# Self-attention in a four-layer attention kernel: reciprocals and rounding factors for two heads at a time, transposes and value products one head later

## The diff under test

VectorE takes one reciprocal of two columns for every two heads, behind the maximum of the next even head, instead of one of one column for each head. GpSimd makes the factors of two heads in one instruction of two columns, with one drain, and then rounds the two heads one after the other. TensorE issues transposes of head h - 4 and value products of head h - 5 behind the scores of head h, one head later than before; VectorE's evacuations follow (head h - 4), and ScalarE's copy of the finished tile moves from behind head 3 to behind head 4.

```diff
+            def sa_factors(t, pair):
+
+                i = 2 * pair % SAB
+                pool.wait_ge(signal("sa_rec"), t * (H // 2) + pair + 1)
+                if not (isinstance(t, int) and t * H + 2 * pair < SAB):
+                    pool.wait_ge(signal("sa_tp"), t * H + 2 * pair - SAB + 2)
+                g.tensor_tensor(rfac[:, i:i + 2], rrec[:, i:i + 2], inv[:, 3:4].broadcast_to((P, 2)), ALU.mult)
+                g.drain()
+
             def sa_round(t, h):
                 i = h % SAB
-                k = t * H + h
-                pool.wait_ge(signal("sa_rec"), k + 1)
-                if not (isinstance(t, int) and k < SAB):
-                    pool.wait_ge(signal("sa_tp"), k - SAB + 1)
-                g.tensor_tensor(rfac[:, i:i + 1], rrec[:, i:i + 1], inv[:, 3:4], ALU.mult)
-                g.drain()
                 g.tensor_scalar(RN[:, i, :], EX[:, i, :], rfac[:, i:i + 1], HROUND, ALU.mult, ALU.add).then_inc(signal("sa_rn"), 1)
 
             def sa_tile(t, last):
                 for h in range(H):
+                    if h % 2 == 0:
+                        sa_factors(t, h // 2)
                     sa_round(t, h)
...
-                    if h >= 3:
-                        sa_transposes(t, h - 3)
+                    if h >= 4:
+                        sa_transposes(t, h - 4)
                     elif before is not None:
-                        sa_transposes(t - 1, h - 3 + H)
-                    if h >= 4:
-                        sa_values(b, t, h - 4)
+                        sa_transposes(t - 1, h - 4 + H)
+                    if h >= 5:
+                        sa_values(b, t, h - 5)
                     elif before is not None:
-                        sa_values(before, t - 1, h - 4 + H)
+                        sa_values(before, t - 1, h - 5 + H)
...
-            for h in range(H, H + 4):
-                if h < H + 3:
-                    sa_transposes(T - 1, h - 3)
-                sa_values(B - 1, T - 1, h - 4)
+            for h in range(H, H + 5):
+                if h < H + 4:
+                    sa_transposes(T - 1, h - 4)
+                sa_values(B - 1, T - 1, h - 5)
...
-                    if h == 4:
+                    if h == 5:
                         sa_output(t - 1)
...
-            def sa_reciprocal(t, h):
-                dve.wait_ge(signal("sa_exp"), t * H + h + 1)
-                v.reciprocal(rrec[:, h % SAB:h % SAB + 1], rsum[:, h % SAB:h % SAB + 1]).then_inc(signal("sa_rec"), 1)
+            def sa_reciprocals(t, pair):
+
+                i = 2 * pair % SAB
+                dve.wait_ge(signal("sa_exp"), t * H + 2 * pair + 2)
+                v.reciprocal(rrec[:, i:i + 2], rsum[:, i:i + 2]).then_inc(signal("sa_rec"), 1)
...
                     sa_max(t, h)
-                    if h >= 1:
-                        sa_reciprocal(t, h - 1)
+                    if h % 2 == 0:
+                        if h:
+                            sa_reciprocals(t, h // 2 - 1)
+                        elif not first:
+                            sa_reciprocals(t - 1, H // 2 - 1)
+                    if h >= 4:
+                        sa_evacuate(t, h - 4)
                     elif not first:
-                        sa_reciprocal(t - 1, H - 1)
-                    if h >= 3:
-                        sa_evacuate(t, h - 3)
-                    elif not first:
-                        sa_evacuate(t - 1, h - 3 + H)
+                        sa_evacuate(t - 1, h - 4 + H)
...
-            sa_reciprocal(T - 1, H - 1)
+            sa_reciprocals(T - 1, H // 2 - 1)
+            sa_evacuate(T - 1, H - 4)
             sa_evacuate(T - 1, H - 3)
```

## What the kernel has to compute

```python
def _fq(x, delta, zp, n_bits):
    xi = _round_ste(x / delta) + zp
    xq = jnp.clip(xi, 0.0, 2.0 ** n_bits - 1.0)
    return (xq - zp) * delta

def _attn(x, ctx, wq, wk, wv, wo, bo, dq, dk, dv, dw):
    ...
    sim = jnp.einsum('bhid,bhjd->bhij', _fq(q, dq, 128.0, 8), _fq(k, dk, 128.0, 8)) * SCALE
    attn = jax.nn.softmax(sim, axis=-1)
    out = jnp.einsum('bhij,bhjd->bhid', _fq(attn, dw, 0.0, 8), _fq(v, dv, 128.0, 8))
    out = out.transpose(0, 2, 1, 3).reshape(b, n, D)
    return out @ wo + bo
...
h1 = _ln(x, ln1_g, ln1_b)
x = _attn(h1, h1, a1_wq, a1_wk, a1_wv, a1_wo, a1_bo, d_q1, d_k1, d_v1, d_w1) + x
```

## Where the time went without the edit

| | |
|---|---|
| time, median of 3 runs | 1341.25 us (1338.56 to 1342.74) |
| time of the profiled execution | 1338.17 us |
| span of the profiled execution | 1336.5 us |
| granted TensorE clock, mean | 0.923 |
| busy in the span: TensorE matmul, VectorE, ScalarE, GpSimd | 79%, 72%, 58%, 46% |
| roundings of the self-attention (line 435) | 256 of 1.12 us, from 499.0 to 1003.8 us |
| row maxima of the self-attention (line 1347) | 256 of 1.217 us |

### Profiler output for the unedited kernel

The page is one execution under the profiler, slowest core; times in us unless marked ns, Lnnn a source line. Parts: engine busy times, 40 slices in busy tenths (PEclk is TensorE's granted clock), DMA queues, the critical chain, the costliest instruction groups (busy, mean ns, idle before and its releaser), DMA issues.

```text
span 1336.5 us, 27951 instructions
## 1 busy us (share of the span) xinstructions
PE 1057.3 (79%) x10135; PEld 735.7 (55%) x10135; DVE 962.9 (72%) x1582; ACT 770.1 (58%) x1496; POOL 609.4 (46%) x776
## 2 busy tenths in 40 slices
PE   5489988998999877777677777777765476699998
PEld 3377776785666544444455455454453345465565
DVE  3479999995122449999999999999994899522211
ACT  3367877765222348788888888888871465412110
POOL 2044444442000018888888888888861445400000
PEclk8799999999999989999989998998995677799999
DMA  4304001100000100000000000000000000000000
GB/s 128 67 9 144 19 20 62 49 2 1 0 0 0 63 1 1 2 0 0 0 0 0 1 1 0 0 0 0 0 0 0 0 1 1 0 0 16 16 16 16
DMA packets 28780, 21.43 MB, mean 16 GB/s; under 512 B 12899, under 2 KB 27173, under 8 KB 28453
## 3 DMA queue, kind: packets, MB, share of 16 engines
q1 hardware_dynamic: 28709, 20.43, 5.2%
HBM read 15.68 MB, written 4.19 MB: 15 GB/s over the span
## 4 chain that ended last, share of the span: by engine, by line
PE 36%; DVE 24%; issue 19%; POOLq 6%; POOL 6%; ACT 4%; SPq 2%; DVEq 1%; DMA 1%; ACTq 0%
PE MP L651 8%; DVE nmx L1347 8%; PE SP L802 8%; PE SP L672 4%; DVE sm L1140 4%; PE SP L721 4%; DVE mx L1125 3%; POOLq L434 3%; POOLq L393 3%; DVE E L1129 3%; POOL E L435 2%; DVE ET L1359 2%; PE SP L700 2%; POOL A L394 2%; SPq L298 1%
## 5 line engine op out<-in xcount | busy, mean ns | idle before, releaser
L1347 DVE TENSOR_REDUCE nmx<-SP 128x1 f32<-128x1024 f32 x256 | 311.5, 1217 | 13.7 <-PE SP L721 12.9
L1001 ACT ACTIVATE hT<-SP,nms,sim_scale 128x1024 f32<-128x1024 f32 x256 | 308.4, 1205 | 12.1
L435 POOL TENSOR_SCALAR E<-hT,rfac 128x1024 f16<-128x1024 f32 x256 | 286.7, 1120 | 44.8 <-issue 44.8
L721 PE MATMUL SP<-A,ET 128*128 128x512 bf16 x512 | 166.6, 410 | 96.2 <-ACT hT L1001 91.9
L391 POOL TENSOR_TENSOR E<-E,rec 128x1232 f32<-128x1232 f32 x64 | 143.9, 2249 | 214.1 <-DVE rec L1145 136.6
L731 PEld LDWEIGHTS TP<-ident,E 128*128 128x128 f16 x2048 | 139.2, 103 | 101.9 <-POOL E L435 65.1
L731 PE MATMUL TP<-ident,E 128*128 128x128 f16 x2048 | 169.3, 230 | 18.4 <-POOL E L435 17.7
L1359 DVE TENSOR_SCALAR ET<-TP 128x1024 bf16<-128x1024 f16 x256 | 173.7, 679 | 2.1 <-PE TP L731 1.8
L997 ACT ACTIVATE nms<-nmx,sim_scale 128x1 f32<-128x1 f32 x256 | 75.4, 294 | 83.8 <-DVE nmx L1347 83.0
L739 PE MATMUL MP<-V,ET 128*128 128x16 bf16 x2048 | 90.7, 171 | 31.4 <-DVE ET L1359 16.2
L802 PE MATMUL SP<-XT,big 128*128 128x512 f32 x256 | 110.6, 593 | 1.5 <-ACT XT L872 1.5
(11 more groups left out here) (189 smaller groups left out, 1744.6 us busy)
## 6 DMA issues: line engine op xcount, KB each, us to landing
X<-in_x SPq DMA_DIRECT2D x4, 512.0 KB, 5.4
big<-in_L_xattn_W SPq DMA_DIRECT2D x2, 1024.0 KB, 7.2
scratch<-AT SPq DMA_DIRECT2D x4, 512.0 KB, 2.7
A<-scratch SPq DMA_DIRECT2D x2, 1024.0 KB, 5.6
big<-in_L_xattn_ff_w SPq DMA_DIRECT2D x1, 2048.0 KB, 7.8
out<-X SPq DMA_DIRECT2D x4, 512.0 KB, 2.9
w_L_xattn_ff_w<-in_L_xattn_ff_w SPq DMA_DIRECT2D x1, 1024.0 KB, 10.4
hT<-in_L_xattn_Wk SPq DMA_DIRECT2D x3, 256.0 KB, 6.4
```

What stands on the lines that cost most here:

```text
L435: g.tensor_scalar(RN[:, i, :], EX[:, i, :], rfac[:, i:i + 1], HROUND, ALU.mult, ALU.add).then_inc(signal("sa_rn"), 1)
L721: mm = pe.matmul(SP[:, 2 * (h % 2) + c, :], QM[:, h, :], KT1[:, h // HH, b * S + c * 512:b * S + (c + 1) * 512], start=True, stop=True)
L1001: s.activation(EX[:, h % SAB, :], SP[:, 2 * (h % 2):2 * (h % 2) + 2, :].rearrange("p a n -> p (a n)"), ACT.Exp, bias=nms[:, h % 2:h % 2 + ...
L1347: v.tensor_reduce(nmx[:, h % 2:h % 2 + 1], SP[:, 2 * (h % 2):2 * (h % 2) + 2, :].rearrange("p a n -> p (a n)"), AX, ALU.max, negate=True). ...
```

## Expected

Self-attention was taken as limited by turns by GpSimd, VectorE's maximum and the score-buffer ring. Some 5 us plus 2 to 3 us, less 1 to 2 us for the drain, gave net about 6 us: 1335.5 us, range 1329 to 1341.

## Timing with the edit

About level: a run takes 0.31% more time than it did.

The changed kernel took 1347.67 us (1342.21 to 1353.13), the kernel before in the same comparison 1343.05 us (1338.56 to 1346.23): a ratio of 1.0031, 95% interval 1.0019 to 1.0042. It is slower by about 4 us, where 6 us less were forecast.

What follows compares the result with a forecast made beforehand.

Steps and rivals of the forecast that it cites:

- GpSimd sets the pace for a third of the pairs: Self-attention loop: where GpSimd sets the pace, 3.70 us falls to 3.59 us, 0.11 us a pair, some 5 us.
- the ring of scores, maximum, scaling and exponential: Self-attention loop through two score buffers, from scores back to scores; two turns taken as 3.59 us apart.
- VectorE's missing reciprocals give 2 to 3 us: Self-attention, where VectorE sets the pace: at most 0.07 us a pair, 0.03 us counted for the other 85 pairs.
- TensorE waits no longer than before: Self-attention: the even head's rounding starts a head later, its transposes too, so no added TensorE wait.
- One to two us for the drain at the end: Loop end: last head's rounding follows its neighbour's and one more head drains, costing 1 to 2 us.
- The way to the other side that was named: Paired GpSimd roundings hold exponential buffers, ScalarE waits 0.04 us a pair: gain lost, 1346 us; chance of slower 0.09.

## Review

### Why the prediction was wrong

**The main cause.** The changed kernel is 4 us slower because TensorE's clock falls to 1.2 GHz a second time in some tiles: six times in the trace, at head 5 or 8, with tiles of 32.80 us in the mean instead of 31.73 us, 6.4 us in all. All falls of the self-attention cost about 11 us after and about 5 us before; the change itself gave back some 2 us, 1.2 us of it in the second tile and about 0.1 us in each of the others. Two runs show it. With two useless products more per head on TensorE the falls at these heads were gone, though the wait ahead of them was not (14.6 us), and the changed kernel came from 0.31% above the kernel before (interval 0.19% to 0.42%) to 0.09% below it (0.20% below to 0.02% above), while the same products left the kernel before where it was (0.9998). With ScalarE's copy of the finished tile put back one head, which takes away a wait of TensorE of 1.2 us per tile (18.4 us over 15 tiles), the falls at heads 5 and 8 were gone as well, and the kernel took 1329.7 us, 1.06% less than before. The 20 executions of the changed kernel fit this: the one with the highest granted clock (0.923 over the whole kernel) was the shortest, 1342.21 us, the one with the lowest (0.909) the longest, 1353.13 us.

**GpSimd sets the pace for a third of the pairs, and there 0.11 us a pair comes back, 5 us: wrong.** That GpSimd would get by with 3.34 us instead of 3.70 us for two heads was right (3.36 us). But the ring of scores, maximum, scaling and exponential was sized from its two closest turns, 3.59 us. The medians in the middle of a tile are 1.80 and 1.85 us, 3.65 us for two heads, before and after alike. GpSimd's share of the chain of waits before (8.6% and 6.1%) was an average over tiles that differ. Followed tile by tile, the chain has GpSimd's drain line for 14.9 us of the second tile, for 7.4 us of the first and for 3.4 to 7.7 us of four of the last six; in the eight tiles from the third to the tenth it does not appear. The second tile is the one that became shorter, by 1.2 us; elsewhere the ring ended about as late as before.

**VectorE's missing reciprocals give 2 to 3 us: near in size, in part by luck.** The prediction spread this over 85 pairs, but in the middle of a tile the steps did not change (1.80 and 1.85 us). Heads 12 to 15 of the 16 tiles take 3.9 us less. Of this 1.8 us are 0.05 to 0.06 us behind the maxima of heads 13 and 15, where a reciprocal is missing. 2.2 us lie behind head 14, where the reciprocal stayed; there the prediction had nothing. What became shorter there is a copy of 128 x 2 numbers in the statistics, which before ended only 0.02 us after the GpSimd rounding that ran beside it and lasted 0.26 to 0.87 us in 14 of 15 tiles; after the change it lasts 0.17 us. The Trainium skill (SBUF — State Buffer, "Who interferes with whom") says that VectorE copies that work in a two-port mode and GpSimd exclude each other for a whole instruction; the ends that coincide to 0.02 us agree with that, though no run shows in which mode this copy works.

**TensorE waits no longer than before: the step that failed.** The transposes indeed wait no longer for GpSimd (65.1 us of waiting became 5.4 us). But the time did not vanish: TensorE does the transposes at once and then waits for the next exponential (its weight loads 63.9 us before, 79.8 us after), and it waits for the copy of the finished tile as before (15.1 us, then 18.4 us). The sum had no term for what TensorE's idle time does to its clock, and so put it at nothing. Here it cost 6 us: right behind the wait for the copy TensorE's clock fell in four of 15 tiles, and in two more it fell at head 8; transposes then took 1.06 us instead of 0.61 and scores about 1.0 us instead of 0.60, and scores are on the ring. The Trainium skill (TensorE: Matmul & The Clock Gate, "What's actually happening") says that the clock is gated by how busy TensorE has been of late. That the falls went when TensorE was given useless work agrees with this; the rows ahead of the wait alone do not show it, with 3.46 us of work in 6.40 us ahead of one such fall and 3.31 us in a tile without one.

**One to two us for the drain at the end: right.** The last evacuation ended 6.46 us after the last maximum instead of 5.24 us.

**The way to the other side that was named, ScalarE waiting for one of the four exponential buffers: not what happened.** The list of ScalarE's waits in the changed kernel has only those for VectorE's maxima.

**Where the room made on GpSimd went.** It is there, behind the wait for the copy. Taking that wait away in the kernel before, by moving the copy one head earlier, brought nothing (1.0006, interval 0.9991 to 1.0021): the first six heads got 4.5 us shorter and the last four 4.6 us longer, behind GpSimd's roundings, whose drain line then holds 21.1% of the chain of waits in the self-attention instead of 8.6%. Taking it away in the changed kernel brought 18 us: about 8 us for the wait itself and about 9 us for the falls, which cost about 2 us in that loop instead of about 11 us (tiles of 30.81 us without a fall and 31.09 to 31.16 us with one at heads 0 or 1); heads 6 to 11 alone, which have nothing of the copy in them, became 5.4 us shorter. The change moved the copy one head later along with the transposes, so that the wait remained.

**The two halves.** The pairing by itself is very bad (1422.9 us, 6.0% slower, since the second rounding of a pair comes later and TensorE stands in front of it); the later transposes by themselves gave 1.0009 (0.9999 to 1.0020), with four falls at heads 5 and 8.

**What stays open.** In the order of before TensorE waits for the same copy, a head earlier, and there the trace has one such fall and not six. Why the wait does more harm one head later was not settled, nor why the clock falls behind it in some tiles and not in others that look alike. The counts of falls are those of one execution for each kernel; the times are medians of many. The trace of before is of a short execution of its kernel (1338.17 us at a granted clock of 0.923, where 29 other executions have medians of 1343.85 us and 0.917), so its usual number of falls is probably higher than the 12 counted. Of the 18 us, what the falls at heads 0 and 1 contribute was not tried apart: nine falls in all are left in that trace, and three of them stand elsewhere, at head 14.

### What to carry to other kernels

Relieving an engine pays only as far as the next limit, and the next one must be sized by the median of its period and not by its best turn. When a pipeline is made one step longer, look at every place that hands a buffer back, such as the copy of a finished tile: here one head earlier for that copy was 18 us in the changed kernel, against 4 us for the change itself, and nothing in the kernel before, where GpSimd was the next limit. And before calling TensorE's idle time free, look at the granted clock behind it: waits that lie together can cost more in slow matmuls afterwards than they last.

### What the runs showed of the hardware

A fall of TensorE's clock to 1.2 GHz costs very different amounts by where it lands: about 0.45 us at heads 0 and 1 of a tile (31.7 against 31.3 us), 0.7 to 1.0 us when a second one comes at head 5, just behind a wait, 1.5 us when it meets the output projection at head 8 (1.91 us long instead of 1.03 us), and nothing at head 14 of the changed kernel with its copy put back (30.81 to 30.82 us with and without).

Useless products on TensorE can make a kernel faster, here by some 5 us, and they can also cost: the same two products made a tile without a fall about 0.2 us longer in the changed kernel.

A copy of 128 x 2 numbers on VectorE lasted 0.17 us or up to 0.87 us, by the phase of the GpSimd rounding beside it, and took back the whole gain of a change elsewhere.
